# Stationary up weights in the expert slots, router preparation in the output stage, logits with tokens on the partitions

## What was changed

1. In the slots the up weights become the stationary operand and the transposed rows the moving one, so that the product comes out transposed already; the two transposes of the middle and one of the two ScalarE copies go. ScalarE copies the slot's up weights out of the ring of experts into one of two tiles.
2. Statistics of tiles 0 to 13, the normalised rows of group 0, the high parts of all shared and router weights and the low parts of five of the nine are made in the output stage; group 1's rows are made on VectorE.
3. The logits have tokens on the partitions: 128 tokens are stationary, the router weights (16 columns) are moving. VectorE copies them out of PSUM.
4. The exponentials of the gates come after the last slot, and the order of TensorE's shared products around the planning is another one.

The core of the diff:

```diff
 output_stage
 gpsimd
+            router.pool_start(pool)
+            router.factors_on_pool(pool, 0)
+            shared.on_pool(pool, range(3))
+            router.factors_on_pool(pool, 1)
+            shared.on_pool(pool, range(3, 1 + KD))
+            router.factors_on_pool(pool, 2)
 scalar
+            act.wait_ge(norm.normed, NT)
+            shared.on_scalar(act, range(len(shared.parts)))
+            act.wait_ge(router.offset_ready, 1)
+            for i in range(GT):
+                router.row_on_scalar(act, kept.x, i, router.rows[:, i, :])
 vector
+            rows(NG - 2, range(3))
+            router_stats(0, 3)
+            router.means_on_vector(dve, 0)
+            rows(NG - 2, (3,))
+            router_stats(4, 6)
+            rows(NG - 1, (0,))
+            router_stats(7, 8)
+            router.means_on_vector(dve, 1)
+            rows(NG - 1, (1,))
+            router_stats(9, 11)
+            router.means_on_vector(dve, 2)
+            rows(NG - 1, (2,))
+            router_stats(12, 13)
+            rows(NG - 1, (3,))
 route_stage
 scalar
             def hidden(s, i):
                 act.wait_ge(slot_up, s + 1)
-                wait_count(act, mid_turned, s - 1)
-                act.activation(mid[i][:, :], up_bank[i][:, 0:HID], ACT.Gelu).then_inc(mid_ready, 1)
-                act.wait_ge(mid_turned, s + 1)
                 wait_count(act, y_filled, s - 1)
-                act.activation(mid_t[i][:, :, :].rearrange("p j t -> p (j t)"), mid_bank[i][:, 0:HID], ACT.Copy
+                act.activation(mid_t[i][:, :, :].rearrange("p j t -> p (j t)"), up_bank[i][:, 0:HID], ACT.Gelu
                                ).then_inc(mid_t_ready, 1)
+            def up_weights(s, i):
+                e = act.value_load(slot_expert[0:1, bass.ds(s, 1)], min_val=0, max_val=E1 - 1)
+                place = act.value_load(slot_place[0:1, bass.ds(s, 1)], min_val=0, max_val=RING - 1)
+                act.wait_ge(w_ready, e + 1)
+                wait_count(act, slot_up, s - 1)
+                act.activation(w_slot[i], w_ring[:, bass.ds(place, 1), 0:CU].rearrange("p o m -> p (o m)"), ACT.Copy
+                               ).then_inc(w_copied, 1)
-            def hidden_and_store(s, i):
+            def hidden_and_store(s, i, more=True):
+                if more:
+                    up_weights(s + 1, 1 - i)
                 hidden(s, i)
                 store(s - 1, 1 - i)
 vector
-            for g in range(NG):
-                x_stats(g)
+            router.stats_on_vector(dve, kept.x, range(NT - 2, NT))
+            router.means_on_vector(dve, NG - 1)
+            normed_x(1)
             low_x(0)
             low_x(1)
+            dve.wait_ge(set_pool, 2)
+            members(0, best(0))
             low_x(2)
-            members(0, best(0))
+            members(1, best(1))
             low_x(3)
-            members(1, best(1))
             members(2, best(2))
-            split_hidden(0, (0,))
             members(3, best(3))
-            split_hidden(0, (1,))
+            split_hidden(0, (0, 1))
 tensor
             def logits_part(g):
...
-                wait_count(pe, logit_read, g)
-                for k in range(KD):
-                    done = product(pe, logit_bank[:, :], [w[:, k] for w in w_route],
-                                   [turned_x(part, g, slice(0, GW))[:, k] for part in range(2)],
-                                   first=(k == 0), last=(k == KD - 1))
+                wait_count(pe, logit_read, g - 1)
+                for i in range(GT):
+                    pe.wait_ge(lo_ready, g * GT + i + 1)
+                    for k in range(KD):
+                        done = product(pe, filled_logits(g)[:, i], [turned_x(part, g, tile_cols(i))[:, k] for part in range(2)],
+                                       [w[:, k] for w in w_route], first=(k == 0), last=(k == KD - 1))
                 done.then_inc(logit_filled, 1)
-            def up(s, i, place):
+            def up(s, i):
                 pe.wait_ge(xt_ready, s + 1)
+                pe.wait_ge(w_copied, s + 1)
...
-                wait_count(pe, mid_ready, s - 1)
-                for k in range(KD):
-                    done = pe.matmul(up_bank[i][:, 0:HID], xt[i][:, k], w_ring[:, bass.ds(place, 1), k * HID:(k + 1) * HID]
-                                     .rearrange("p o m -> p (o m)"), start=(k == 0), stop=(k == KD - 1))
+                wait_count(pe, mid_t_ready, s - 1)
+                for j in range(HJ):
+                    for k in range(KD):
+                        col = k * HID + j * P
+                        done = pe.matmul(up_bank[i][:, j * P:(j + 1) * P], w_slot[i][:, col:col + P], xt[i][:, k],
+                                         start=(k == 0), stop=(k == KD - 1))
             def step(s, i, turn_next=True, behind=True):
-                e = expert(s)
-                pe.wait_ge(w_ready, e + 1)
                 if turn_next:
                     turn(s + 1, 1 - i)
-                if behind:
-                    turn_mid(s - 1, 1 - i)
-                up(s, i, place_of(s))
+                up(s, i)
                 if behind:
                     down(s - 1, 1 - i, place_of(s - 1))
             x_turns(0)
             x_turns(1)
             logits_part(0)
-            up_part(0, (0,))
             x_turns(2)
-            turn_logits(0)
             logits_part(1)
-            up_part(0, (1,))
             x_turns(3)
-            turn_logits(1)
             logits_part(2)
-            turn_logits(2)
             logits_part(3)
-            turn_logits(3)
-            up_part(0, (2,))
+            up_part(0, (0,))
             count_members()
-            up_part(0, (3,))
+            up_part(0, (1, 2, 3))
             down_part(0)
-            up_part(1, (0, 1, 2))
+            up_part(1, (0,))
             sum_ids()
-            up_part(1, (3,))
+            up_part(1, (1, 2, 3))
             down_part(1, (0,))
```

More of the change, by code:

```diff
@@ L991, in rows_on_vector, with __init__, stats_on_vector, means_on_vector @@
                           ALU.subtract, ALU.mult).then_inc(self.normed, 1)
+class RouterNorm:
+    def __init__(self, mem):
+        self.stats, self.meanvar = mem.sb("route_stats", [P, NT, 6]), mem.sb("route_meanvar", [P, NT, 2])
+        self.vareps, self.minus_mean, self.minus_half, self.rstd, self.offset = (mem.sb("route_" + n, [P, NT]) for n in (
+            "vareps", "minus_mean", "minus_half", "rstd", "offset"))
+        self.rows = mem.sb("route_rows_even", [P, GT, D])
+        self.stats_ready, self.meanvar_ready = mem.sem("route_stats_ready"), mem.sem("route_meanvar_ready")
+        self.half_set, self.vareps_ready = mem.sem("route_half_set"), mem.sem("route_vareps_ready")
+        self.rstd_ready, self.offset_ready = mem.sem("route_rstd_ready"), mem.sem("route_offset_ready")
+        self.normed = [mem.sem(f"route_normed{g}") for g in range(NG)]
+        self.row_stored = [[mem.sem(f"row5_stored{b}_{i}") for i in range(GT)] for b in range(2)]
+    def stats_on_vector(self, dve, x, tiles):
+        for n in tiles:
+            dve.bn_stats(self.stats[:, n, :], x[:, n, :]).then_inc(self.stats_ready, 1)
+    def means_on_vector(self, dve, g):
+        for n in range(g * GT, (g + 1) * GT):
+            dve.wait_ge(self.stats_ready, n + 1)
+            dve.bn_aggr(self.meanvar[:, n, :], self.stats[:, n, :]).then_inc(self.meanvar_ready, 1)
+    def pool_start(self, pool):
+        pool.memset(self.minus_half[:, :], -0.5).then_inc(self.half_set, 1)
+        pool.wait_ge(self.half_set, 1)
+    def factors_on_pool(self, pool, g):
+        part = slice(g * GT, (g + 1) * GT)
+        pool.wait_ge(self.meanvar_ready, g * GT + GT)
+        pool.tensor_scalar(self.vareps[:, part], self.meanvar[:, part, 1], LN_EPS, None, ALU.add).then_inc(self.vareps_ready, 1)
+        pool.tensor_scalar(self.minus_mean[:, part], self.meanvar[:, part, 0], -1.0, None, ALU.mult).then_inc(self.vareps_ready, 1)
+        pool.wait_ge(self.vareps_ready, 2 * g + 2)
+        pool.tensor_tensor(self.rstd[:, part], self.vareps[:, part], self.minus_half[:, part], ALU.pow).then_inc(self.rstd_ready, 1)
+        pool.wait_ge(self.rstd_ready, g + 1)
+        pool.tensor_tensor(self.offset[:, part], self.minus_mean[:, part], self.rstd[:, part], ALU.mult).then_inc(self.offset_ready, 1)
+    def row_on_scalar(self, act, x, n, out):
+        act.activation(out, x[:, n, :], ACT.Identity, scale=self.rstd[:, n:n + 1], bias=self.offset[:, n:n + 1]
+                       ).then_inc(self.normed[n // GT], 1)
+    def row_on_vector(self, dve, x, n, out):
+        dve.tensor_scalar(out, x[:, n, :], self.meanvar[:, n, 0:1], self.rstd[:, n:n + 1],
+                          ALU.subtract, ALU.mult).then_inc(self.normed[n // GT], 1)
@@ L1411, in output_stage @@
         norm = Norm(mem, "out_norm", GN_EPS, kept.passed)
+        shared, router = kept.shared_split, kept.router_norm
         gamma_beta = sb("gamma_beta", [P, 2, KD])
@@ L1440, in _ @@
```

(176 more changed lines are left out.)

## What the kernel has to compute

```python
x = x + _L0_xattn_ref(..., _layernorm(x), ctx_2048)          # a recurrence over time
x = x + _L0_ffn_ref(_layernorm(x), ...)                      # 16 small experts, dense
x = x + _L1_xattn_ref(_layernorm(x), ctx_2048, ctx_2048, ...)  # attention; ends in W * Y @ wo_w
x = x + _L1_ffn_ref(_layernorm(x), ...)                      # the routed layer, below

def _L1_ffn_ref(x, Wsh_up, Wsh_down, Wrt_up, Wrt_down, W_router):
    xt = x.reshape(B * S, H)                                 # H = 512
    sh_mid = gelu(einsum('th,ehd->ted', xt, Wsh_up))         # 2 shared experts, D = 256 each
    shared_out = einsum('ted,edh->th', sh_mid, Wsh_down)
    probs = softmax(xt @ W_router)                           # 16 routed experts
    top_v, top_i = top_k(probs, 2)
    gate = sum(one_hot(top_i, 16) * top_v[..., None], axis=1)
    rt_mid = gelu(einsum('th,ehd->ted', xt, Wrt_up))
    routed_out = einsum('ted,edh->th', rt_mid * gate[:, :, None], Wrt_down)
    return shared_out + routed_out
```

## Where the time went without the edit

| | us |
|---|---|
| median of 3 runs (1108.05 to 1110.91) | 1109.82 |
| the profiled execution, its own time | 1108.87 |
| span of the profiled execution | 1107.1 |
| TensorE (PE) busy | 931.7 (84%) |
| VectorE (DVE) busy | 694.2 (63%) |
| ScalarE (ACT) busy | 500.1 (45%) |
| GpSimd (POOL) busy | 388.4 (35%) |

### Its profile

The page is one execution under the profiler, slowest core; times in us unless marked ns, Lnnn a source line. Parts: engine busy times, 40 slices in busy tenths (PEclk is TensorE's granted clock), DMA queues, the critical chain, the costliest instruction groups (busy, mean ns, idle before and its releaser), DMA issues. The chain is left out here.

```text
span 1107.1 us, 14625 instructions
## 1 busy us (share of the span) xinstructions
PE 931.7 (84%) x4163; PEld 726.1 (66%) x4165; DVE 694.2 (63%) x1185; ACT 500.1 (45%) x902; POOL 388.4 (35%) x332
## 2 busy tenths in 40 slices
PE   1248768889999999996699698598789999999998
PEld 1137546667787777874577577486667666666676
DVE  5978989557777777775643477586685323232256
ACT  3425343357888878875233456242733111111111
POOL 4522100037787787873300000310601222222175
PEclk9998879989999999998799799799899999999999
DMA  6210100032121221213000220300423566764377
GB/s 219 77 38 0 38 1 1 1 110 97 61 104 66 90 104 52 104 52 104 1 1 0 67 76 0 116 1 1 152 76 124 194 202 230 236 200 131 96 228 238
DMA packets 37255, 102.16 MB, mean 92 GB/s; under 512 B 5136, under 2 KB 6160, under 8 KB 34640
## 3 DMA queue, kind: packets, MB, share of 16 engines
q1 hardware_dynamic: 22832, 66.76, 17.1%
q0 software_dynamic: 6320, 20.71, 6.6%
q10 hardware_dynamic: 8064, 14.21, 3.5%
HBM read 80.82 MB, written 20.84 MB: 92 GB/s over the span
## 5 line engine op out<-in xcount | busy, mean ns | idle before, releaser
L764 POOL TENSOR_TENSOR expert_hid<-expert_prod,expert_gates 128x512 f32<-128x512 f32 x128 | 212.7, 1666 | 66.8 <-DVE expert_prod L842 65.3
L842 DVE TENSOR_TENSOR expert_prod<-up,expert_relu 128x512 f32<-128x512 f32 x128 | 88.0, 688 | 73.3 <-ACT expert_relu L802 73.3
L1975 DVE COPY slot_y<-row 128x512 f32<-128x512 f32 x47 | 32.5, 692 | 137.9 <-PE row L2153 137.9
L1728 POOL DMA_INDIRECT slot_rows<-xn_scratch,slot_token x47 | 45.0, 958 | 193.5 <-PE turn L2127 145.7
L797 ACT ACTIVATE expert_relu<-gate 128x512 f32<-128x512 f32 x128 | 76.5, 598 | 49.8 <-PE gate L61 49.2
L833 DVE TENSOR_TENSOR expert_hidp_lo<-expert_hid,expert_hidp_hi 128x512 fp32r<-128x512 f32 x128 | 96.1, 752 | 0.1
L2143 PE MATMUL up<-w_ring,slot_xt 128*128 x376 | 90.6, 384 | 2.4 <-issue 2.0
L2153 PE MATMUL row<-w_ring,slot_mid_t 128*128 x188 | 88.4, 593 | 0.6 <-ACT slot_mid_t L1791 0.6
L790 ACT ACTIVATE expert_hidp_hi<-expert_hid 128x512 fp32r<-128x512 f32 x128 | 80.2, 626 | 3.8 <-POOL expert_hid L764 1.9
L802 ACT ACTIVATE expert_relu<-expert_relu 128x512 f32<-128x512 f32 x128 | 79.7, 623 | 0.1
L2143 PEld LDWEIGHTS up<-w_ring,slot_xt 128*128 128x128 f32 x376 | 67.7, 190 | 13.1 <-issue 5.7
(11 more groups left out here) (361 smaller groups left out, 2406.9 us busy)
## 6 DMA issues: line engine op xcount, KB each, us to landing
expert_gates<-gate_scratch SPq DMA_DIRECT2D x16, 1024.0 KB, 5.2
y_scratch<-slot_y ACTq DMA_DIRECT2D x47, 256.0 KB, 2.3
w_ring<-in_wrt_up SPq DMA_DIRECT2D x16, 512.0 KB, 3.9
w_ring<-in_wrt_down SPq DMA_DIRECT2D x16, 512.0 KB, 5.6
expert_raw<-in_experts SPq DMA_DIRECT2D x16, 384.0 KB, 3.1
x_rows<-in_x SPq DMA_DIRECT2D x4, 1024.0 KB, 5.3
ctx_t<-in_ctx_t SPq DMA_DIRECT2D x4, 1024.0 KB, 5.1
ctx_raw<-in_ctx_t SPq DMA_DIRECT2D x4, 1024.0 KB, 4.8
```

The costliest lines, as they stand in the source:

```text
L764: pool.tensor_tensor(hid[:, m % 4], prod[:, m % 2], gates[:, i, g * GW:(g + 1) * GW], ALU.mult).then_inc(hid_ready, 1)
L842: dve.tensor_tensor(prod[:, m % 2], up_bank[m % 2][:, :], relu2[:, m % 2], ALU.mult).then_inc(prod_ready, 1)
```

## Forecast, written ahead of the run

TensorE alone was taken to set the time in the slot loop, and to be full in the logits. From 1109.8 us, 9 saved in the slots and 1.5 lost ahead of them gave about 1102 us, range 1090 to 1114.

## On the chip

Slower: a run takes 1.3% more time than it did.

The changed kernel takes 1124.13 us (median of 4 runs, 1119.09 to 1129.49) against 1110.11 us before (4 runs); the ratio is 1.013, with a 95% interval of 1.0066 to 1.0194. It is slower, by 1.3%.

What follows compares the result with a forecast made beforehand.

Steps and rivals of the forecast that it cites:

- At 0.11 us, 21 us for four groups: Router logits: 48 products a group in place of 12, at 0.11 us each, 21 us in place of 13.
- its way to end slower: Logits: 16-column products let the clock fall, logits take 46 us, kernel about 1126 us; slower endings 0.17.
- 9 us from the slots: Slot loop: 0.19 us saved a slot, 9 us in 47 slots.
- The matmuls of a slot: Slots: sixteen up matmuls of 128 columns with new weights take 1.76 us, nearly the 1.73 of eight wide ones.
- ScalarE is idle for most of a slot: Slots: ScalarE gains a copy of 1024 columns, but was taken to be idle for most of a slot.
- The start of the route stage: From route stage start to first logits: statistics, router weights and first rows leave, about 9 us less.
- 1 to 2 us given back by the output stage: Output stage: may give back 1 to 2 us of the 9 us gained before the first logits.
- Lanes numbered later, 2 us: Ahead of the slots: VectorE numbers lanes only after the first shared rows, now later; may cost 2 us.
- The forecast's own terms ahead of the slots: Ahead of the slots: opposing gains and losses, counted in the forecast as 1 to 2 us lost.
- 8 lost: Router logits ahead of the slots: 21 us in place of 13 with their transposes, since TensorE is full there.

Runs made afterwards that it cites:

- both edits: The changed kernel with 128 columns moving in the logit products and ScalarE's two register reads ahead of the store: 1096.08 us, ratio 0.9888 to the kernel before.

## Afterwards

### Why the prediction was wrong

The forecast was 1102 us, faster than before; measured were 1124.13 us against 1110.11. The main cause is TensorE's clock. While the router logits are formed with 16 columns moving, it is granted 0.50 of full speed (1.2 GHz) for some 50 us, from 780 to 830 (the logits, the transposes between them and the first wide products behind them), with the engine busy throughout. With the same products streaming 128 columns the clock was 0.95 to 1.00, and the kernel took 1104.46 us: 19.7 us less.

- **"At 0.11 us, 21 us for four groups": the step that failed.** The 192 products started 0.213 us apart, 41 us in all, so this term was 20 us short; the transposes between the groups doubled with them, from 1.74 to 3.53 us a group. The price came from attention scores with 128 moving columns, which ran at a clock of 1.00. It is right at that clock: with wider products put back between the groups, the 16-column products started 0.11 us apart as long as the clock was up. What was wrong was to carry the clock along with the price. The forecast named this very fall as its way to end slower, with a time of about 1126 us, and gave all slower endings 0.17. Nothing in the rows before showed the clock under narrow products; the chance was too low for a case without evidence. That its 1126 us came so near is in part luck: it priced a product at 0.24 us where 0.213 was measured, and counted on 9 us from the slots, of which 1.1 came.
- **Was it the order?** In part. The change also took wide shared products from between the logit groups. With them put back the kernel took 1118.77 us, about 5 less, though the runs overlap (1116.83 to 1123.34 against 1119.09 to 1129.49). In its profile 83 of the 192 products ran at the raised clock, and twice, at 804 and 814 us, the clock fell to 0.50 again under narrow products without an idle moment. The width makes the larger part.
- **The matmuls of a slot: right.** Sixteen up matmuls of 128 columns were forecast at 1.76 us, and took 1.79; a slot was to take 3.91 us and took 3.94 once nothing else held it. The new weights added no time beyond that, as forecast: 0.11 us for each matmul with its load.
- **"ScalarE is idle for most of a slot": true, and no argument.** ScalarE is busy for 50.5 of the 160 us from 880 to 1040. But the 9 us of the slots did not come: 192.7 us became 191.6. ScalarE's idle time lies ahead of the store of a result. Two reads of registers from SBUF and the copy of the weights stand behind that store in its program, and the chain shows them one after the other: the reads took 2.13 us with their gaps, and the copy came late, so that every second slot took 4.3 to 4.7 us in most of the loop. With the reads issued ahead of the store every slot between the first and the last took 3.94 us, and the stretch 179.2 us. That is 13.5 less than before the change, where 9 had been forecast from 0.19 us a slot: before, the slots were not all 4.10 us long, but took up to 4.76.
- **The start of the route stage: right to the first logits.** Forecast were 9 us less to the first logits, with 1 to 2 us given back by the output stage; the logits started 10.7 us earlier (778.21 for 788.87). Whether the output stage gives anything back is not shown: the route stage starts at 770.97 us for 772.43 before, but at 770.63 to 774.70 in the four kernels tried afterwards, whose output stage is the same.
- **Lanes numbered later, 2 us: right in kind.** TensorE waits 1.2 us for VectorE ahead of the products that sum the slots' ids, which it did not before. The forecast's own terms ahead of the slots (9 less, 1 to 2 back, 8 lost, 2 lost) add up to 2 to 3 us lost and not to its 1 to 2. With 128 columns moving, and the clock up, the first slot started at 850.5 us for 851.69 before: with the clock up that stretch came out 3 to 4 us better than these terms.

With both causes taken away (128 columns moving, and the reads ahead of the store) the kernel took 1096.08 us, so the ideas of the change were worth 13 us against the 1109.19 of before, 1.1%.

The Trainium skill, page "TensorE: Matmul & The Clock Gate", section "LDWEIGHTS (loading the stationary operand)", says that a load's time goes by its columns, P / 1.2 in ns; for 128 columns this gives an estimate of 107 ns. The traces agree at the full clock in the spacing that a load costs, 0.11 us between starts whether 16 or 128 columns move, though a load's own record is longer, 0.19 us. At a clock of 0.50 the spacing is 0.21 us, and there the measurement decides.

The Trainium skill says on the same page, section "Part 1: The HAM clock gate (the "warmup" mystery)", that "the default state is throttled, and activity releases the throttle". The trace shows that what the profile counts as busy does not settle this: TensorE was busy for 50.00 of the 50 us from 780 to 830, and the clock was 0.50.

### What to carry to other kernels

Read the clock column beside the busy time: a price per matmul taken from one stretch holds for another only if the clock does, and a stretch of products with few moving columns can lose it while TensorE looks full. An engine that is idle for most of a loop can still be late: ask where in its queue the new work stands, and what in front of it waits. Put register reads that depend on nothing ahead of the wait, not behind it.

### What was not expected of the hardware

- Streaming eight times the columns, seven eighths of them thrown away, made each logit product twice as fast (0.11 for 0.21 us), by way of the clock.
- One read of a register from SBUF by ScalarE held its queue for 0.93 us (0.29 for the other of the pair); with the small steps between them two reads took 2.13 us, twice the copy of 1024 columns behind them (1.06 us).
- Some of these kernels scatter, and the recorded mean clock goes with it for the most part. With the reads ahead of the store, four runs took 1105.36 to 1107.61 us at 0.935 to 0.938, and six 1114.66 to 1118.63 at 0.924 to 0.927. The changed kernel took 1119.09 and 1119.62 at 0.935, 1128.65 at 0.926, but also 1129.49 at 0.933. Narrow products are not needed for it: with both edits the runs took 1092.05 and 1093.69 us at 0.947 and 0.948, and 1098.47 and 1099.46 at 0.940. No kernel was profiled at both of its times, so where in the kernel they part stays open.
